# Second attention: the mix with tokens on the partitions, and key sums from eight more columns

**Profile.** The page is one execution under the profiler, slowest core; times in us unless marked ns, Lnnn a source line. Parts: engine busy times, 40 slices in busy tenths (PEclk is TensorE's granted clock), DMA queues, the critical chain, the costliest instruction groups (busy, mean ns, idle before and its releaser), DMA issues.

```text
span 420.0 us, 9131 instructions
## 1 busy us (share of the span) xinstructions
PE 381.7 (91%) x3580; PEld 308.1 (73%) x3580; DVE 285.2 (68%) x923; ACT 224.5 (53%) x393; POOL 85.8 (20%) x178
## 2 busy tenths in 40 slices
PE   0599978897999999999999999999999999988787
PEld 0488768656777878887787879878878786756676
DVE  3744656654987867776997768677668683587663
ACT  2547742464665348766555267856663366325531
POOL 3875200504020013121200105040000222400100
PEclk9999999999999999999999999999999999999999
DMA  7821000010000000200000000000000000000000
GB/s 199 209 58 50 5 2 0 23 50 2 2 2 2 2 2 23 73 2 2 2 2 2 2 2 23 27 0 2 3 2 2 0 2 25 2 0 2 1 2 27
DMA packets 16722, 8.77 MB, mean 21 GB/s; under 512 B 4760, under 2 KB 16424, under 8 KB 16552
## 3 DMA queue, kind: packets, MB, share of 16 engines
q1 hardware_dynamic: 16680, 8.19, 7.1%
HBM read 7.14 MB, written 1.05 MB: 19 GB/s over the span
## 4 chain that ended last, share of the span: by engine, by line
PE 71%; DVE 16%; ACT 5%; issue 2%; SPq 2%; DMA 1%; POOL 1%; DVEq 0%; POOLq 0%
PE ps L1645 9%; PE ps L1305 9%; PE ps L1312 8%; PE ps L1306 7%; PE ps L1309 7%; PE ps L1396 5%; PE ps L1425 5%; PE ps L1449 5%; PE ps L1537 3%; PE ps L1556 3%; PE ps L1413 3%; DVE qT L909 2%; ACT probs L1193 2%; DVE b_nrm L938 2%; PE ps L1483 2%
## 5 line engine op out<-in xcount | busy, mean ns | idle before, releaser
L749 POOL TENSOR_TENSOR b_rs<-b_mv,eps 128x4 f32<-128x4 f32 (+1 forms) x13 | 2.6, 202 | 219.1 <-DVE b_mv L932 219.1
L890 DVE TENSOR_SCALAR probs<-probs 120x512 f32<-120x512 f32 x64 | 27.2, 427 | 28.3 <-ACT probs L1193 25.5
L1645 PE MATMUL ps<-down_w,hid 128*128 128x128 f32 x320 | 39.9, 277 | 0.0
L1645 PEld LDWEIGHTS ps<-down_w,hid 128*128 128x128 f32 x320 | 37.7, 192 | 1.2 <-issue 0.7
L1199 ACT COPY qT<-ps 128x512 f32<-128x512 f32 x32 | 18.8, 587 | 36.7 <-PE ps L1425 36.7
L1193 ACT ACTIVATE probs<-ps 120x512 f32<-120x512 f32 x64 | 33.3, 603 | 4.1 <-PE ps L1396 4.1
L1449 PE MATMUL ps<-wo_s,qT 128*128 128x128 f32 x256 | 32.7, 279 | 1.9 <-DVE qT L909 1.9
L1285 ACT ACTIVATE hid<-ps 128x512 f32<-128x512 f32 (+1 forms) x50 | 25.3, 513 | 15.3 <-PE ps L1309 13.5
L1449 PEld LDWEIGHTS ps<-wo_s,qT 128*128 128x128 f32 x256 | 30.0, 192 | 4.5 <-DVE qT L909 2.8
L1396 PE MATMUL ps<-qT,kT 64*120 64x128 f32 x512 | 32.1, 275 | 0.0
L1396 PEld LDWEIGHTS ps<-qT,kT 64*120 64x120 f32 x512 | 29.1, 180 | 3.5 <-issue 2.4
(11 more groups left out here) (268 smaller groups left out, 917.1 us busy)
## 6 DMA issues: line engine op xcount, KB each, us to landing
c_in<-in_ctx_dram SPq DMA_DIRECT2D x8, 240.0 KB, 3.4
x_in<-in_x_dram SPq DMA_DIRECT2D x4, 256.0 KB, 2.9
kT<-in_L_xattn_Wkv_dram SPq DMA_DIRECT2D x1, 1024.0 KB, 8.3
hid<-in_L_ffn_w_dram SPq DMA_DIRECT2D x2, 512.0 KB, 5.7
out_dram<-xs SPq DMA_DIRECT2D x3, 256.0 KB, 2.3
kT<-in_L_xattn_Wq_dram SPq DMA_DIRECT2D x1, 512.0 KB, 6.2
wo_s<-in_L_xattn_Wo_dram SPq DMA_DIRECT2D x1, 512.0 KB, 7.4
hid<-in_L_ffn_sfc_dram SPq DMA_DIRECT2D x3, 128.0 KB, 4.8
```

Of the source, the lines that this page charges most:

```text
L890: dve.tensor_scalar(probs[:, c], probs[:, c], EXP_LOW, EXP_HIGH, ALU.max, ALU.min).then_inc(sems["p_ready"], 1)
L1645: last = pe.matmul(bank(name, t)[:, j * D:(j + 1) * D], hid[:, i, b * N:(b + 1) * N], down_w[:, i, :], start=(i == EB and j == 0), stop=(i ...
```

**Starting point.**

| what | value |
|---|---|
| median of 3 runs (lowest, highest) | 421.64 us (421.6, 421.72) |
| the profiled execution: its own time, span | 421.77 us, 420.0 us |
| TensorE matmul busy | 381.7 us, 91% |
| TensorE weight load busy | 308.1 us, 73% |
| VectorE busy | 285.2 us, 68% |
| ScalarE busy | 224.5 us, 53% |
| chain that ended last | TensorE 71%, VectorE 16%, ScalarE 5% |

**Task.**

```python
for h in range(NUM_HEADS):
    s = STRIDE_LIST[h]
    K_h = K[:, h, ::s, :]
    V_h = V[:, h, ::s, :]
    scores = jnp.einsum('btd,bsd->bts', Q[:, h], K_h) * scale
    attn = jax.nn.softmax(scores, axis=-1)
    head_outs.append(jnp.einsum('bts,bsd->btd', attn, V_h))
out = jnp.stack(head_outs, axis=2).reshape(B, T, D_MODEL)
return out @ Wo.T + bo
```

**Change tried.** The transposed exponentials become the stationary side (128 token columns) and `vd` the moving side. `vd` gets eight more columns for each half of the heads, constant ones that pick a head's keys, so the same matmuls also make the key sums. The mix comes out with tokens on the partitions. ScalarE's copy, the transposes back (`b_merge` on TensorE) and VectorE's sums are gone; `b_merge` is now a reciprocal and a product that read PSUM, once for each pair of sequences. In the woven turns the mix of a sequence is issued after the scores of the next one; in the tail some steps change places and seven warm matmuls are left out.

```diff
-        vd = sb("vd", [S, GB, KBLK, 2, 64])
+        VC = 64 + HALF
+        vd = sb("vd", [S, GB, KBLK, 2, VC])
...
+        head_row = sb("head_row", [P, KBLK, HALF])
...
-        use("mix", 7)
-        use("mix_n", 5)
+        for u in range(2):
+            use(("half", u, "mix"), 7)
...
+        def mixed_of(t, u):
+            return bank(("half", u, "mix"), t)[:, 0:4 * VC].rearrange("p (a c) -> p a c", c=VC)
...
                 else:
-                    yield from [("a_exp", b, c) for c in range(4)]
+                    yield from [*[("a_exp", b, c) for c in range(4)], ("b_mix", b - 1)]
                 yield ("b_probs", b)
+                if b == 2:
+                    yield ("b_merge", 0)
...
-                yield from [("b_mix", b), ("a_av", b)]
                 if b + 1 == GB:
-                    yield ("a_rden",)
+                    yield from [("b_mix", b), ("a_av", b), ("a_rden",), ("b_merge", 1)]
+                else:
+                    yield ("a_av", b)
...
-            yield from [("b_merge",), ("a_spread", 0), ("a_spread", 1), ("a_spread", 2), ("a_spread", 3), ("b_merge_turn",)]
+            yield from [("a_spread", 0), ("a_spread", 1), ("a_spread", 2), ("a_spread", 3), ("b_merge_turn",)]
...
-            yield from [("b_merge", 0), ("b_shift", 3), ("b_merge_turn", 0), ("b_probs", 2), ("b_exp", 3), ("b_out1", 0), ("b_ln4_stats", 0)]
-            yield from [("b_warm", 1, 4), ("b_mix", 2), ("b_probs", 3), ("b_ln4", 0), ("b_warm", 3, 3), ("b_mix", 3), ("b_turn4", 0), ("b_merge", 1)]
-            yield from [("b_warm", 6, 3), ("b_gate", 0)]
+            yield from [("b_merge", 0), ("b_shift", 3), ("b_probs", 2), ("b_merge_turn", 0), ("b_exp", 3), ("b_out1", 0), ("b_ln4_stats", 0)]
+            yield from [("b_mix", 2), ("b_probs", 3), ("b_ln4", 0), ("b_warm", 3, 3), ("b_turn4", 0), ("b_mix", 3), ("b_merge", 1)]
+            yield from [("b_gate", 0)]
             first, second = (half_steps(u) for u in range(2))
-            yield from first[0:2]
-            yield ("b_merge_turn", 1)
+            yield from first[0:1]
+            yield from [("b_merge_turn", 1), *first[1:2]]
...
             def b_probs(t, b):
-                wait(dve, "p1_ready", t, b + 1)
                 if not in_tail(t):
                     wait_full(dve, ("p1T", b, 1), t)
                     dve.tensor_copy(p1T_of(t)[:, 1, :], bank(("p1T", b, 1), t)[0:S]).then_inc(moved_of(("p1T", b, 1), t), 1)
-                for i in range(4):
-                    last = dve.tensor_reduce(by_heads(sums[:, b], i), by_keys(p1_of(t, b)[:], i), AX.X, ALU.add)
-                last.then_inc(sems["sums_ready"], 1)
...
+            def b_merge(t, u):
+                total = mixed_of(t, u)[:, :, 64:]
+                by_head = rsum[:, 2 * u:2 * u + 2].rearrange("p b (h e) -> p (b h) e", h=2)
+                wait_full(dve, ("half", u, "mix"), t)
+                dve.reciprocal(by_head, total).then_inc(sems["rsum_ready"], 1)
+                wait(dve, "rsum_ready", t, u + 1)
+                dve.tensor_tensor(mix_n_of(t)[:, tok_of(u)].rearrange("p (a e c) -> p a e c", a=4, c=DH1),
+                                  mixed_of(t, u)[:, :, 0:64].rearrange("p a (e c) -> p a e c", c=DH1),
+                                  by_head.unsqueeze(3).broadcast_to([P, 4, HALF, DH1]), ALU.mult).then_inc(moved_of(("half", u, "mix"), t), 1)
...
             def b_mix(t, b):
-                u = b // 2 if in_tail(t) else None
-                if b == seqs(u)[-1]:
-                    n, name = tok_of(u), of("mix", u)
-                    wait_full(act, name, t)
-                    act.copy(mix_u_of(t)[:, n], bank(name, t)[:, 0:n.stop - n.start]).then_inc(moved_of(name, t), 1)
-                    if u == 1:
-                        act.activation(table_cell[:], eps[:], ACT.Silu)
+                if in_tail(t) and b == GB - 1:
+                    act.activation(table_cell[:], eps[:], ACT.Silu)
...
-                for k in range(KBLK):
-                    for h in range(2):
-                        last = pe.matmul(bank(name, t)[64 * h:64 * h + 64, i * N:(i + 1) * N], vd[:, b, k, h, :],
-                                         p1T_of(t)[:, h, k * N:(k + 1) * N], start=(k == 0), stop=(k == KBLK - 1))
-                if b == seqs(u)[-1]:
+                for h in range(2):
+                    for k in range(KBLK):
+                        last = pe.matmul(mixed_of(t, b // 2)[:, 2 * i + h], p1T_of(t)[:, h, k * N:(k + 1) * N], vd[:, b, k, h, :],
+                                         start=(k == 0), stop=(k == KBLK - 1))
+                if i == 1:
                     last.then_inc(full_of(name, t), 1)
 
-            def b_merge(t, u=None):
-                name = of("mix_n", u)
-                if u == 0:
-                    wait(pe, "shifted", t, 3)
-                wait_moved(pe, of("mix", u), t)
-                wait_free(pe, name, t)
-                for i, b in enumerate(seqs(u)):
-                    last = turn(bank(name, t)[:, i * N:(i + 1) * N], mix_u_of(t)[:, b * N:(b + 1) * N])
-                last.then_inc(full_of(name, t), 1)
```

More of the change, by code:

```diff
@@ L262, in gated_layers @@
         for u, (p, q, r) in enumerate([(5, 6, 7), (0, 1, 2)]):
-            for name, bk in [("mix_n", p), ("mix_t", q), ("o1", p), (("xT", 2), r), ("lgT", p)]:
+            for name, bk in [("mix_t", q), ("o1", p), (("xT", 2), r), ("lgT", p)]:
                 tail_use(("half", u, name), bk)
@@ L389, in gated_layers @@
                         ("hid_ready", UNITS - 1), ("g2_step", UNITS), ("kmask_ready", 2), ("s1_done", GB), ("max_ready", GB), ("shifted", GB), ("p1_ready", GB),
-                        ("sums_ready", GB), ("rsum_ready", 1),
+                        ("rsum_ready", 2),
                         ("top_ready", 1), ("top_i_ready", 1), ("dlt_ready", 1), ("ex_ready", 1), ("gate_step", 7), ("dparts_ready", 1)]:
@@ L674, in a_setup @@
                 pool.memset(row_block, 1.0)
+                pool.memset(head_row[:], 0.0)
                 step(pool.memset(disp[:], 0.0))
@@ L709, in a_setup @@
                     select(m4, [[0, 2], [k, 2], [0, DH1]], first + k - 1, -1, ALU.is_ge, 0.0)
+                for k in range(2):
+                    step(pool.memset(head_row[:, k, 4 * k:4 * k + 1], 1.0))
+                by_half = head_row[:].rearrange("p k (j i) -> p k j i", i=4)
+                step(pool.tensor_copy(by_half[:, 2, :, 1:2], mask_b3[:, 0, :, 0:1]))
+                step(pool.tensor_copy(by_half[:, 3, :, 2:4], mask_b4[:, 0, :, :, 0]))
+                for b in range(GB):
+                    pool.tensor_copy(vd[:, b, :, :, 64:], head_row[0:S].unsqueeze(2).broadcast_to([S, KBLK, 2, HALF]))
                 e4 = exp_sel32[:].rearrange("p g (s n) -> p g s n", s=2)
@@ L988, in b_v1 @@
                     dve.tensor_copy(vd[:, b, j, :, 32 * j:32 * j + DH1], pv[:, 0, :, 32 * j:32 * j + DH1])
-                dve.tensor_tensor(vd[:, b, 2].rearrange("p h (j c) -> p h j c", j=2)[:, :, :, DH1:2 * DH1],
+                dve.tensor_tensor(vd[:, b, 2, :, 0:64].rearrange("p h (j c) -> p h j c", j=2)[:, :, :, DH1:2 * DH1],
                                   pv[:, 1].rearrange("p h (j c) -> p h j c", j=2)[:, :, :, DH1:2 * DH1],
@@ L992, in b_v1 @@
                 r = 2 * (KEYS[2] + KEYS[3])
-                dve.tensor_tensor(vd[0:r, b, 3].rearrange("p h (j c) -> p h j c", j=2)[:, :, :, 2 * DH1:4 * DH1],
+                dve.tensor_tensor(vd[0:r, b, 3, :, 0:64].rearrange("p h (j c) -> p h j c", j=2)[:, :, :, 2 * DH1:4 * DH1],
                                         pv[0:r, 2].rearrange("p h (j c) -> p h j c", j=2)[:, :, :, 2 * DH1:4 * DH1],
@@ L1019, in b_shift @@
                 if before > 0:
-                    wait(dve, "sums_ready", t, before)
-                    if in_tail(t):
-                        wait_full(dve, ("p1T", before - 1, 1), t)
+                    wait_full(dve, ("p1T", before - 1, 1), t)
                 for i in range(4):
@@ L1548, in b_mix @@
             def b_mix(t, b):
-                u = b // 2 if in_tail(t) else None
-                name, i = of("mix", u), b - seqs(u)[0]
+                name, i = ("half", b // 2, "mix"), b % 2
                 if i == 0:
@@ L1553, in b_mix, with b_merge_turn @@
                 wait_all_moved(pe, [("p1T", b, h) for h in range(2)] + [("v1", j) for j in range(GB) if b == 0], t)
-                for k in range(KBLK):
-                    for h in range(2):
-                        last = pe.matmul(bank(name, t)[64 * h:64 * h + 64, i * N:(i + 1) * N], vd[:, b, k, h, :],
-                                         p1T_of(t)[:, h, k * N:(k + 1) * N], start=(k == 0), stop=(k == KBLK - 1))
-                if b == seqs(u)[-1]:
+                for h in range(2):
[3 more added lines that the diff above has]
+                if i == 1:
                     last.then_inc(full_of(name, t), 1)
-            def b_merge(t, u=None):
-                name = of("mix_n", u)
+            def b_merge_turn(t, u=None):
```

(12 more changed lines are left out.)

**After the run.** Slower: a run takes 2.0% more time than it did.

The changed kernel takes 429.84 us (median of 4 runs, 429.1 to 433.14), the kernel before 421.62 us: a ratio of 1.0195, with a 95% interval of 1.0158 to 1.0233. It is slower by 8.2 us. An execution with a mean granted TensorE clock of 0.992 to 0.996 in place of 1.000 is up to about 4 us longer than the shortest of its kernel, and two of the four of the changed kernel are such; the two traces compared here are both at 1.000, and their spans differ by 7.1 us.

A forecast was written before the change was run, and what follows sets the result against it. TensorE was taken to set the time where the change acts. Longer mixes of 2.96 us less 1.9 us relief gave about +1.0 us for each of three groups, the last even: 421.6 + 3.0 = 424.6 us, range 416.5 to 426.5.

The forecast's parts named there:

- the side: Whole kernel: slower than before given 0.55, within 0.2% 0.12, faster 0.33.
- the size of the longer mix: Second attention's mix on TensorE: 16 passes x 110 ns = 1.76 us, 0.74 us more each, 2.96 us per group of four.
- the relief: Each of the first three groups: 1.9 us in all off, from transposes, VectorE sums and TensorE idle places.
- The load sets the pace: Mix passes: loading 128 stationary columns takes about 110 ns, so the shorter stream of 72 does not help.
- The other case that the prediction weighed: Mix passes: 72-column stream sets the pace, 63 ns a pass, mix cost unchanged, kernel 416.5 us; faster was given 0.33.
- passes from the first attention's output product: 128x128 passes, 16 in 1.79 us, whose spacing was taken to agree with about 110 ns for a mix pass.
- the booking of the sums: End of the turn: VectorE's sums of 1.18 us leave it, counted within the 1.9 us relief.
- the last two terms: Relief per group: VectorE's sums, 1.18 us, and last mixes moved to where TensorE idled, 0.72 us.
- TensorE's longer queue: End of the turn: TensorE's own queue becomes the path, so not all the relief comes off; 1.9 us taken.
- The last group: Tail: longer mix on a chain of waits against a shorter merge and earlier table load; taken as even.

**Why the prediction had the side and missed the size.**

The prediction was 424.6 us, between 416.5 and 426.5, with slower as the likelier side; the measured median is 429.84 us against 421.62 us before, above the range. The side came out for the reason given, a longer mix on TensorE. Two terms of the sum were wrong, the size of the longer mix and the relief set against it, and both erred towards a faster kernel.

**The main cause.** The mix of the second attention became longer on TensorE, which is the path in the woven turns: from 1.02 to 1.94 us for each of 12 sequences there, and from about 1.1 to between 1.74 and 1.98 us in the last group, some 14 us in all. Before, its passes loaded 64 columns of values and alternated between the two column halves of the array, 64 ns a pass; now each loads 128 token columns over the whole array, 121 ns a pass. When every product was split in two, one for each half, with all else as in the changed kernel, a mix took 1.15 us and the kernel 419.31 us (ratio to the kernel before 0.9937, 0.9914 to 0.996). So what costs the time is loading the full width in one pass: the split kernel keeps the turned orientation, the eight columns for the key sums and the new order, and is not slower than the kernel before.

**The load sets the pace, not the stream.** This step of the prediction held. With 64 columns loaded in place of 128, the other tokens left out, a pass fell to 72 ns and the kernel to 418.96 us; with 36 columns streamed in place of 72, the other heads left out, it stayed at 119 ns and the kernel at 430.48 us. The other case that the prediction weighed, that the shorter stream would set the pace at 63 ns a pass, did not happen. The Trainium skill's page "TensorE: Matmul & The Clock Gate", section "LDWEIGHTS (loading the stationary operand)", says that a load's time goes by its columns and not by its rows. The trace of the kernel before agrees: a load of 120 columns shows 180 ns with 64 rows (first attention's scores) and 182 ns with 128 rows (values of the second attention), and one of 64 columns shows 137 ns.

**The term of the mix was too small.** The prediction took 110 ns a pass, from the slope of the loads' durations and from the 112 ns of passes of 128x128, and thus 0.74 us more for each mix. It was 121 ns and 0.92 us, which makes 0.7 us more for the four mixes of a turn. That passes from the first attention's output product could stand for the mix was the wrong step. A wider stream of 128 columns made it 124 ns, and alternating the place of accumulation left it at 121; what makes the difference of 9 ns was not found.

**The relief was too large.** The prediction took off 1.9 us for each of three turns, out of 0.51 for four transposes, 1.18 for VectorE's sums at the end of the turn and 0.72 for places where TensorE idled. A turn grew by about 2.55 us with four mixes longer by 3.7 us in all, so 1.1 us came off, 0.8 us less. The step that failed is the booking of the sums: they stood in the chain of waits, but TensorE worked beside them, and the last two terms count the same idle time. Before, the 9.80 us from the last scores of a turn to the first output product had 0.80 us in which TensorE waited, and only 0.41 us of that was the wait behind the sums, so no more than that could be won there. After, the stretch is 11.46 us with 11.12 us of TensorE's work; 0.46 us of its waiting is gone and the other 0.7 us of the relief is work that left TensorE, the four transposes above all, which had taken 0.59 us until the next product began. With the sums put back into the changed kernel, 24 us of reductions, the stretch took 11.46 us again and the kernel 429.84 us, the same as without. The prediction itself said that TensorE's longer queue would become the path there, but it still booked most of the sums.

**The last group** was taken as even. It shrank by 0.4 us, longer mixes included; which of its changes paid for the mixes, no run separates.

Put together, a turn was forecast at +1.0 us; 0.7 for the mixes and 0.8 for the relief bring it to 2.5, and 2.54 to 2.59 were measured. Three turns less 0.4 us in the last group make 7.3 us, beside the 7.1 us between the two spans and the 8.2 us between the medians.

**What to carry to other kernels.**

Where a product is short, count the columns that each pass loads as the stationary side, and look at whether neighbouring products sit in different column halves of the array; turning a product round can shorten the stream and double the pass. Work taken off another engine is worth at most the idle time that the engine on the path spends behind it: here 0.41 us, where the work was 1.18 us on the chain. Then add the new work of the engine that waits: if that fills the gap, the relief is worth nothing. A spacing read from other passes of the same width is an estimate, here 9 ns too low in 121, and over 256 passes that matters.

**What the runs showed of the hardware.**

A pass that loaded 128 columns of 120 rows in fp32 took 119, 121 and 124 ns with 36, 72 and 128 columns streamed: 92 more columns streamed cost 5 ns.

Two column halves of the array with the same rows load and multiply beside each other: 32 passes of 64 columns took 1.15 us, as long as 16 such passes in one half alone. The Trainium skill's page "TensorEngine Tiling (Array Packing)", section "Key Properties", says that different tiles can run LdWeights and Matmul in parallel; this pair of runs agrees, at 36 ns a pass against 72.

In the two halves the length of the stream does seem to count. With 64 columns loaded and the halves in turn, a pass took 36 ns with 72 columns streamed in the split kernel and 64 ns with 128 in the kernel before, 0.50 ns a column in both. The two kernels also differ in which operand is stationary, and no run changed the stream alone there. The passes of the kernel before (list of the mix's instructions):

```profile
L1556 PE MATMUL ps<-hid,vd x192: 272/273/323, 109.9 to 316.4; 120*64 120x128 f32 x192
```
